# Attention over sixteen images: the two pairs of score banks go half an image apart

### What does this kernel compute?

```python
def attn(x, W_dq, W_uq, W_dkv, W_uk, W_uv, W_o):      # x: 16 images, 114 tokens, 256 channels
    k_eff = (W_dq.T @ W_uq.T @ W_uk).reshape(nh, hs, n_kvl)
    v_eff = jnp.transpose((W_uv.T @ W_o.T).reshape(n_kvl, nh, hs), (1, 0, 2))
    c_kv = x @ W_dkv.T
    q = (x @ W_dq.T @ W_uq.T).reshape(B, T, nh, hs)
    q_lat = jnp.einsum('bqhd,hdl->bhql', q, k_eff)
    attn = jnp.einsum('bhql,bkl->bhqk', q_lat, c_kv) / sqrt(hs)
    causal = jnp.tril(jnp.ones((T, T), dtype=bool))
    attn = jax.nn.softmax(jnp.where(causal[None, None], attn, -jnp.inf), axis=-1)
    y_lat = jnp.einsum('bhqk,bkl->bhql', attn, c_kv)
    return jnp.einsum('bhql,hld->bqhd', y_lat, v_eff).reshape(B, T, C)
...
    h = jnp.concatenate([tokens(x), txt], axis=1)
    h = h + attn(layernorm(h), ...)
    h = h + experts(layernorm(h), ...)                # gate, up, silu, down for 8 experts, routed
```

### Which lines change?

The four banks become two tensors of two banks. Scores, maximum, transposed scores and exponential are done for each pair of banks by itself, and the pairs run half an image apart: a step of TensorE holds the scores of image n+1 on one pair and the transposed scores of image n-1 or n on the other. `mdiag` is doubled. The latent projection is cut in two, the projections of queries, keys and values and other work move to other places in the loop, and the weight splits come in three pieces, at images 2, 4, 8, 10 and 12. VectorE's small routing steps (`distances`, `in_zone`, `largest`, `combined`) stay whole blocks, and its order in the loop is new.

```diff
-        whole = psum("ring", 2048)
-        ring = [whole[:, i * 1024:(i + 1) * 1024] for i in range(2)]
+        ring = [psum(f"ring{i}", 1024) for i in range(2)]
...
-            def exponentials(n):
-                act.wait_ge(st_ps, n + 1)
+            def exponentials(n, a):
+                act.wait_ge(st_ps, 2 * n + a + 1)
                 after(act, pv_ps, n)
-                act.activation(probs[:, :, :], banks(), ACT.Exp).then_inc(exp_done, 1)
-
-            def weights_high(e):
+                act.activation(probs[:, 2 * a:2 * a + 2, :], pair(a), ACT.Exp).then_inc(exp_done, 1)
+
+            def weights_high(e, pieces=range(PIECES)):
                 act.wait_ge(stage_in, 16 * (e + 1))
-                act.copy(expert_cols(wh, e), stage[:, :]).then_inc(wh_ready, 1)
+                for i in pieces:
+                    part = slice(i * EW // PIECES, (i + 1) * EW // PIECES)
+                    act.copy(expert_cols(wh, e)[:, part], stage[:, part]).then_inc(wh_ready, 1)
 
...
+                exponentials(n - 1, 1)
+                if n in IN_TWO:
+                    weights_high(SPLITS.index(n), range(PIECES - 1))
+                if n == 10:
+                    weights_high(3)
+                if n % 2 == 0:
+                    p = (n + 4) // 2
+                    if p < G:
+                        high_x(p)
+                    p = (n + 2) // 2
+                    if p < G:
+                        keys_out(p)
+                if n == 7:
+                    act.wait_ge(scales_ready, 8)
+                    x2_norm(0)
+                if n == 11:
+                    distance_exps(0)
+                weighted_out(n - 1)
                 if n == 10:
                     inhibition_exp(0)
-                weighted_out(n - 1)
+                if n in (7, 15):
+                    x2_high(0 if n == 7 else 2)
+                    x2_norm(1 if n == 7 else 3)
+                exponentials(n, 0)
+                if n == NI - 1:
+                    exponentials(n, 1)
                 if n % 2 == 1:
...
-            def maximum(n):
+            def maximum(n, a):
                 after(dve, m_ps, n)
-                dve.wait_ge(s_ps, n + 1)
-                dve.tensor_reduce(by_strip(mx[:, :])[:, :, 0:NB], banks().rearrange("p b (j k) -> p b j k", j=NB),
-                                  AX.X, ALU.max).then_inc(max_done, 1)
+                dve.wait_ge(s_ps, 2 * n + a + 1)
+                dve.tensor_reduce(by_strip(mx[:, :])[:, 2 * a:2 * a + 2, 0:NB],
+                                  pair(a).rearrange("p b (j k) -> p b j k", j=NB), AX.X, ALU.max).then_inc(max_done, 1)
 
             def maxima_out(n):
                 dve.wait_ge(m_ps, n + 1)
-                after(dve, st_ps, n)
-                dve.tensor_tensor(mdiag[:, :, :], trans[:, 0:T].unsqueeze(1).to_broadcast([128, NB, T]),
+                after(dve, st_ps, 2 * n - 2)
+                dve.tensor_tensor(mdiag[n % 2][:, :, :], trans[:, 0:T].unsqueeze(1).to_broadcast([128, NB, T]),
                                   column[:, 2 * PT + 2:2 * PT + 6].unsqueeze(2).to_broadcast([128, NB, T]),
                                   ALU.mult).then_inc(mdiag_ready, 1)
 
...
+            def strips(a):
+                return (2 * a, 2 * a + 1)
+
+            def keys_wait(n):
+                if n % 2 == 0:
+                    pe.wait_ge(keys_ready, n + 2)
+                    pe.wait_ge(queries_ready, n // 2 + 1)
+
+            def block_masks(a):
+                for i in strips(a):
+                    pe.matmul(bank(i)[0:T, 0:TC], later[strip(i), :], keys[strip(i), :].unsqueeze(1).to_broadcast([STRIP, NB, T]),
+                              start=True, stop=False, skip_group_check=True)
...
+            def maxima_and_masks(n, a):
+                for i in strips(a):
+                    pe.matmul(bank(i)[0:T, 0:TC], keys[strip(i), :], mdiag[n % 2][strip(i), :, :].rearrange("p j t -> p (j t)"),
+                              start=True, stop=False, skip_group_check=True)
...
+            def two_heads(n, a, t):
+
+                for i in strips(a):
+                    last = pe.matmul(bank(i)[0:T, 2 * t * T:2 * (t + 1) * T].rearrange("p (a k) -> p a k", a=2),
+                                     queries_of(n, i, t), keys_of(n, i, t), start=False, stop=(t == 1), skip_group_check=True)
+                if t == 1:
+                    last.then_inc(s_ps, 1)
+
+            def one_head(n, a, j):
+
+                for i in strips(a):
+                    last = pe.matmul(bank(i)[0:T, j * T:(j + 1) * T], keys_of(n, i, j // 2)[:, j % 2, :],
+                                     queries_of(n, i, j // 2), start=False, stop=(j == NB - 1), skip_group_check=True)
+                if j == NB - 1:
+                    last.then_inc(st_ps, 1)
+
+            def first_scores():
...
+            def step_a(n):
+
+                if n + 1 < NI:
+                    keys_wait(n + 1)
+                    if n == 0:
+                        pe.wait_ge(max_done, 1)
+                    else:
+                        pe.wait_ge(exp_done, 2 * n - 1)
+                    block_masks(0)
+                if n > 0:
+                    pe.wait_ge(mdiag_ready, n)
+                    pe.wait_ge(max_done, 2 * n + 2)
+                    maxima_and_masks(n - 1, 1)
+                triangles((causal if n + 1 < NI else None, causal_t if n > 0 else None))
+                for j in range(NB):
+                    if j % 2 == 0 and n + 1 < NI:
+                        two_heads(n + 1, 0, j // 2)
+                    if n > 0:
+                        one_head(n - 1, 1, j)
+
+            def step_b(n):
+
+                pe.wait_ge(mdiag_ready, n + 1)
+                if n + 1 < NI:
+                    pe.wait_ge(max_done, 2 * n + 3)
+                else:
+                    pe.wait_ge(exp_done, 2 * n - 1)
+                maxima_and_masks(n, 0)
                 if n == 0:
-                    pe.wait_ge(unit_set, 1 + 3 * NB)
-                if n == 1:
-                    pe.wait_ge(max_done, 1)
+                    pe.wait_ge(max_done, 2)
                 else:
-                    after(pe, exp_done, n - 1)
-                for i in range(NB):
-                    pe.matmul(bank(i)[0:T, 0:TC], later[strip(i), :], keys[strip(i), :].unsqueeze(1).to_broadcast([STRIP, NB, T]),
-                              start=True, stop=False, skip_group_check=True)
-                triangles(causal)
-                for t in range(2):
-                    for i in range(NB):
-                        last = pe.matmul(bank(i)[0:T, 2 * t * T:2 * (t + 1) * T].rearrange("p (a k) -> p a k", a=2),
-                                         queries_of(n, i, t), keys_of(n, i, t), start=False, stop=(t == 1), skip_group_check=True)
-                last.then_inc(s_ps, 1)
+                    pe.wait_ge(exp_done, 2 * n)
+                if n + 1 < NI:
+                    block_masks(1)
+                    triangles((causal_t, causal))
+                else:
...
             for n in range(1, NI):
-                if n + 1 < NI:
-                    scores(n + 1)
-                if n == 1:
-                    pe.wait_ge(z_ready, NTILE)
-                weighted(n - 1)
+                step_a(n)
                 if n % 2 == 1:
                     p = (n + 3) // 2
                     if p < G:
-                        latents(p)
-                    if n == 9:
-                        route(0)
+                        latents(p, (0,))
                 else:
+                    if n == 10:
+                        logits_back(0)
                     p = (n + 2) // 2
                     if p < G:
                         project_qk(p, 0)
+                    if p + 1 < G:
+                        tokens_transposed(p + 1)
+                    if p < G:
                         project_qk(p, 1)
-                    if n == 8:
-                        x2_transposed(1)
-                transposed_scores(n)
-                if n + 1 < NI:
-                    maxima_transposed(n + 1)
-                weighted_transposed(n - 1)
-                if n % 2 == 1:
-                    p = (n + 1) // 2
-                    if p < G:
-                        project_v(p)
-                    if n in (7, 13):
-                        x2_transposed(0 if n == 7 else 2)
-                    if n == 9:
-                        logits_back(0)
-                else:
-                    p = (n + 4) // 2
-                    if p < G:
-                        tokens_transposed(p)
                     if n == 14:
-                        weights_back(0)
-                        pe.wait_ge(wh_ready, 1)
+                        pe.wait_ge(wh_ready, PIECES)
                         pe.wait_ge(wl_ready, PIECES)
                         pe.wait_ge(x2l_ready, 2)
                         pe.wait_ge(v_ready, G)
                         half_product(0, 0, 0)
+                if n == 1:
+                    pe.wait_ge(z_ready, NTILE)
```

(300 more changed lines are left out.)

20 lines of the change are left out of this document (6 added, 14 removed).

### What does the profiler show before the change?

The page is one execution under the profiler, slowest core; times in us unless marked ns, Lnnn a source line. Parts: engine busy times, 40 slices in busy tenths (PEclk is TensorE's granted clock), DMA queues, the critical chain, the costliest instruction groups (busy, mean ns, idle before and its releaser), DMA issues.

```text
span 423.6 us, 9195 instructions
## 1 busy us (share of the span) xinstructions
PE 392.6 (93%) x3677; PEld 341.1 (81%) x3677; DVE 243.8 (58%) x534; ACT 185.7 (44%) x311; POOL 153.6 (36%) x220
## 2 busy tenths in 40 slices
PE   3988998999998779989999999999999999999993
PEld 2876777777787667979999899989999999999982
DVE  4788777777767783445873255663434434444352
ACT  5334436757756545458533364232323223222230
POOL 3272214465254313655632142333323333233330
PEclk9999999999999999989999999999999999999998
DMA  7740000020221122133002112012221101122001
GB/s 204 227 148 24 13 3 23 7 77 3 76 77 34 46 76 49 44 96 99 23 22 47 24 43 68 24 23 49 37 66 31 44 24 43 25 66 46 22 1 44
DMA packets 14210, 22.21 MB, mean 52 GB/s; under 512 B 1887, under 2 KB 12331, under 8 KB 14040
## 3 DMA queue, kind: packets, MB, share of 16 engines
q1 hardware_dynamic: 14168, 21.63, 18.7%
HBM read 19.09 MB, written 1.93 MB: 50 GB/s over the span
## 4 chain that ended last, share of the span: by engine, by line
PE 72%; DVE 10%; ACT 6%; issue 3%; POOL 3%; DMA 2%; SPq 1%; POOLq 0%; DVEq 0%; ACTq 0%
PE ring L89 12%; PE ring L90 11%; PE ring L91 11%; PE proj_a L89 4%; PE proj_a L90 4%; PE proj_a L91 4%; ACT probs L764 4%; PE trans L89 3%; PE trans L91 3%; PE trans L90 3%; PE ring L1555 3%; PE psY L1568 2%; DMA praw<-in_patches 2%; DVE mx L1075 2%; PE ring L1525 2%
## 5 line engine op out<-in xcount | busy, mean ns | idle before, releaser
L657 POOL TENSOR_TENSOR hf<-sg,wu 128x456 f32<-128x456 f32 x64 | 74.6, 1171 | 147.4 <-DVE wu L1297 107.2
L89 PE MATMUL ring<-x2h,expert_w_hi 128*128 128x456 f32 x252 | 93.1, 369 | 0.0
L90 PE MATMUL ring<-x2h,expert_w_lo 128*128 128x456 f32 x252 | 92.8, 368 | 0.0
L91 PE MATMUL ring<-x2l,expert_w_hi 128*128 128x456 f32 x252 | 92.3, 366 | 0.0
L1297 DVE TENSOR_TENSOR wu<-ring,wb 128x456 f32<-128x456 f32 x63 | 39.4, 631 | 83.8 <-PE ring L91 77.3
L880 ACT ACTIVATE sg<-ring 128x456 f32<-128x456 f32 x63 | 34.6, 551 | 108.6 <-PE ring L91 108.6
L1304 DVE TENSOR_TENSOR hl<-hf,hh 128x456 fp32r<-128x456 f32 x64 | 53.4, 839 | 28.1 <-ACT hh L887 26.0
L887 ACT CAST hh<-hf 128x456 fp32r<-128x456 f32 x64 | 36.2, 572 | 37.5 <-POOL hf L657 37.3
L89 PEld LDWEIGHTS ring<-x2h,expert_w_hi 128*128 128x128 f32 x252 | 47.3, 188 | 4.8
L91 PEld LDWEIGHTS ring<-x2l,expert_w_hi 128*128 128x128 f32 x252 | 47.3, 188 | 4.8
L90 PEld LDWEIGHTS ring<-x2h,expert_w_lo 128*128 128x128 f32 x252 | 47.3, 188 | 4.4
(11 more groups left out here) (255 smaller groups left out, 700.9 us busy)
## 6 DMA issues: line engine op xcount, KB each, us to landing
wb<-routing_rows SPq DMA_DIRECT2D x32, 228.0 KB, 3.1
stage<-in_expert_weights SPq DMA_DIRECT2D x8, 768.0 KB, 4.3
out_tokens<-res SPq DMA_DIRECT2D x8, 228.0 KB
praw<-in_patches SPq DMA_DIRECT2D x5, 324.0 KB
h<-in_txt SPq DMA_DIRECT2D x2, 616.0 KB
raw<-in_attn_weights SPq DMA_DIRECT2D x1, 1024.0 KB, 13.3
wproj<-in_W_proj SPq DMA_DIRECT2D x1, 768.0 KB, 6.8
h<-emb SPq DMA_DIRECT2D x16, 36.0 KB
```

The costliest lines, as they stand in the source:

```text
L89: pe.matmul(out, whi, xhi, start=first, stop=False)
L90: pe.matmul(out, wlo, xhi, start=False, stop=False)
L91: return pe.matmul(out, whi, xlo, start=False, stop=last)
L657: pool.tensor_tensor(hf[m][:, :], sg[m][:, :], wu[m][:, :], ALU.mult).then_inc(hf_ready, 1)
```

### How fast was the old version?

| | |
|---|---|
| median of three executions | 426.22 us |
| the profiled execution's own time | 425.33 us |
| its span, first to last instruction | 423.6 us |
| TensorE (PE) busy | 392.6 us, 93% |
| VectorE (DVE) busy | 243.8 us, 58% |
| ScalarE (ACT) busy | 185.7 us, 44% |
| GpSimd (POOL) busy | 153.6 us, 36% |
| granted TensorE clock, mean | 0.993 of full speed |

### What did the forecast say?

TensorE was taken to bound the kernel from about 60 to 165 us, working in one fixed order. 9.1 us of waits removed less 5.2 us left or new gains 3.9 us: 426.2 becomes 422.3 us, range 417.0 to 428.0 us.

### Faster or slower?

Run time went up by 1.7%.

The changed kernel takes 433.56 us (median of four executions, 431.64 to 434.37) against 425.89 us for the kernel before: a ratio of 1.0171, with a 95% interval of 1.0128 to 1.0214. The predicted range ended at 428.0 us.

A forecast was written before the change was run, and what follows sets the result against it.

The forecast's parts named there:

- the sum of what is left or new: TensorE at 60 to 190 us: of 9.1 us of named waits removed, 5.2 us stay or are new.
- the 3.9 us of the forecast: Gain expected from the new order in attention: 9.1 us removed less 5.2 us left or new, from 426.2 to 422.3 us.
- halves of 1.1 and 0.9 us: Estimated lengths of the halved reduction (2053 ns whole) and the halved exponential (1693 ns whole).
- The waits for the exponentials, the maxima and the diagonal: TensorE's waits of 4.0, 3.1 and 2.0 us; 1 us each of maxima's and diagonal's may stay.
- The new wait of the weighted sum for the second half's exponential: TensorE, little work between at odd images, none at image 13: 0.3 to 0.6 us at some six images, about 2.5 us.
- The two steps that work on two strips only: Half-filled TensorE steps at the start and at the end, perhaps 0.7 us more in all.
- The way to the other side: Mixed 228- and 114-column score matmuls overlap worse: 0.25 us at some 31 steps, 7.8 us lost, 430 us; chance of slower 0.20.

### Why was the prediction wrong?

The prediction was 422.3 us, and the kernel takes 433.56 us. The step that failed is the sum of what is left or new: it priced the half-image lag in attention and had no term for the other half of the change, the weight splits at other images, which it so put at nothing without a reason. They brought one wait of 7.6 us. By the medians the late load is 8.7 us of the 11.3 us between forecast and measurement; the rest is that the lag itself gains less than the 3.9 us of the forecast.

**Main cause: the second expert's weights are asked for before they are loaded.** The change moves the first two weight splits from images 4 and 6 to images 2 and 4. The load for the second split stands in SyncE's program behind the stores of all embedding tiles, goes out at 80.44 us and lands 5.82 us later. ScalarE reaches the split at 78.86 us and stands still for 7.4 us; it does not get to `yT`, the copy of the weighted sum that TensorE needs, and TensorE waits 7.6 us. With that load queued ahead of the stores of the last two tiles, and nothing else altered, the kernel took 424.86 us, 8.7 us less. With the first three splits at images 4, 6 and 8 instead it took 423.80 us. And the kernel before, with only its splits moved to images 2 and 4, went from 425.63 to 431.97 us. So the placing of the splits, with the load where it stood, makes the loss, with and without the lag. For the last of these kernels 429.5 us had been expected; that the earlier split also keeps GpSimd from the last embedding tile for 3.77 us had been left out, and not all of the remaining difference is explained.

**A part of the loss is the clock behind the wait.** Windows of the kernel after (us; busy time and instructions of each engine; granted clock, DMA share, GB/s):

```profile
80.00:84.00 4.00, 1.84 (x60) 1.41 (x52) 0.00 (x0) 0.00 (x0) 0.00 (x0) 1.00 0.62 187
84.00:88.00 4.00, 0.00 (x0) 0.00 (x0) 0.12 (x1) 1.73 (x4) 1.03 (x1) 0.71 0.06 23
88.00:92.00 4.00, 2.60 (x15) 2.29 (x15) 3.19 (x7) 2.36 (x5) 2.12 (x3) 0.50 0.00 0
92.00:96.00 4.00, 3.76 (x86) 3.10 (x90) 2.73 (x10) 1.99 (x4) 1.35 (x2) 0.93 0.20 28
```

TensorE stood idle from 81.8 to 89.4 us. Its granted clock was 1.00 until 85 us, 0.50 from 86 to 92 us, which is 1.2 instead of 2.4 GHz, and 1.00 again from 93 us, so about the first 3 us of work behind the wait ran at half the clock. The image after the wait took 7.07 us (`yT` copies at 88.80 and 95.87) where the kernel with the load queued earlier needed 5.75 us (80.86 and 86.61): 1.3 us more, beside the 7.5 us by which the copy itself came later (15.72 against 8.20 us after the one before it). The Trainium skill (TensorE: Matmul & The Clock Gate, What's actually happening) says that the gate goes by how busy the array has been recently and gives these two levels as its states; the trace agrees, with the fall to 0.50 inside the idle stretch and the return to 1.00 behind 3 us of work. These 8.8 us are more than the 6.8 us between the two profiled executions, as the kernel with the late load gained some back later: from the second of these copies to the first SiLU of the experts it took 78.68 against 80.25 us.

**The lag itself: right direction, gain too large.** The prediction said that halves of 1.1 and 0.9 us and the new order would leave 5.2 of 9.1 us and so gain 3.9 us. With the first three splits back at images 4, 6 and 8 the lag gains 1.8 us. Term by term, from the profiled execution of that kernel:

- The waits for the exponentials, the maxima and the diagonal were to fall from 9.1 us to 2.5 + 1 + 1 = 4.5 us; they fell to 3.5 + 0.7 + 0 = 4.2 us. The new wait of the weighted sum for the second half's exponential came as foreseen, but it was 3.5 us in all, seven times and up to 1.3 us, and not 2.5 us at some six images.
- The two steps that work on two strips only were to cost perhaps 0.7 us in all. They save nothing by being half: the first one ran from 45.04 to 46.47 us, 1.43 us, and a full step of four strips takes 1.44 us (151.43 to 152.87 in the kernel before). Since 33 steps now do what 32 did, that is 1.4 us.
- A loss of clock was not in the sum. Three waits of TensorE (0.4, 0.7 and 1.0 us) fall between 151 and 157 us, and the granted clock is 0.57 from 156 to 160 us, where the kernel before had 1.00: 4 us times 0.43 is 1.7 us at most. What brought the clock down there was not tried. That the clock was lower is not only in this trace: its mean was 0.987 to 0.989 in all four executions, against 0.993 to 0.996 in the nine of the kernel before run beside it. The weighted sum that takes 1.00 us elsewhere took 1.75 us there:

```profile
153.43 0.32 PE L1627 MATMUL trans<-ident,mx 114*128 114x114 f32 x1 [0.74 <-DVE mx L1094]
153.67 0.46 PE L1530 MATMUL ring<-mdiag,keys 32*114 32x456 f32 x2
153.98 0.36 PE L1540 MATMUL ring<-causal_t,unit 32*114 32x128 bf16 x8
154.17 1.03 PE L1556 MATMUL ring<-queries,head_keys 32*114 32x114 f32 x16
156.24 1.75 PE L1638 MATMUL psY<-probs,vals 114*32 114x114 f32 x32 [1.03 <-ACT probs L775]
```

Together 4.9 - 1.4 - 1.7 = 1.8 us, but that this is just the difference of the medians is luck. The sum leaves out two other waits of TensorE that fell by 0.9 us (for `x2l` from 0.6 to nothing, for `rt` from 0.7 to 0.4), and the two losses in it were not tried by themselves. In the profiled executions the stretch from the first scores to the first SiLU of the experts went from 126.53 us (40.87 to 167.40) to 124.19 us (41.65 to 165.84), a gain of 2.3 us, and 0.8 us of it was lost by a later start.

**The way to the other side was the wrong one.** The prediction named 430 us for the case that score matmuls of 228 and of 114 columns overlap worse when mixed. They do not. In the kernel after, the changed one, a mixed step began at 153.30 and the next work of TensorE at 154.75 us (the first of the 228-column matmuls at 153.81): 1.45 us, against 1.44 and 1.46 us for the two unmixed steps of the kernel before. With the first three splits at images 4, 6 and 8, 25 of the 29 mixed steps took 1.45 to 1.47 us. The Trainium skill (TensorEngine Tiling (Array Packing), Key Properties) says that row tiles work independently of each other, and these numbers agree. That the predicted 430 us is nearer to the measured time than the forecast is no merit of its reason.

### What carries over to other kernels?

When a consumer of a load moves earlier, follow the load back through the program of the engine that issues it, to the last wait ahead of it there: the data are there only when that wait has ended and the transfer (5.8 us here) has run. A change that does two things needs a price for each: here one wait of 7.6 us outweighed the 4.9 us of waits that the new order took away. To judge the better order by itself, repair the late load first: here that turned a loss of 1.7% into a gain of 0.2 to 0.5%.

### What did the runs show of the hardware that was not expected?

- A step on two of four strips takes as long as one on four. Eight instructions of 228 columns on two strips took 1.00 us, 16 on four strips 1.01 us; 16 of 114 columns on two strips took 1.03 us, 32 on four strips 1.03 us. Work that filled the empty pair of strips cost next to nothing here (1.46 us for most whole steps, 1.43 us for the half step at the start), and a half step is hardly cheaper than a whole one.
- The stretches of lower clock are not tied to a place in the program. In the profiled executions the kernel before had one from 184 to 192 us (0.66 and 0.91 in two windows). The two repaired kernels had one there too (0.60 from 184 to 188 us with the load queued earlier, 0.63 with the splits put back) and another at 156 to 164 us (0.69 and 0.89, and 0.57 in one window). The two kernels with the late load had 1.00 in all these places, and theirs came at 84 to 100 us. So in these executions the long wait early in the span cost some clock there and spared some later. It was no gain over all: the other three executions of the changed kernel had a mean granted clock of 0.978 instead of 0.989 and took 1.6 to 2.7 us more than the profiled one. No trace shows where.
